# A four-layer graph network on one core: lots of eight tiles in place of lots of four in layers 0, 2 and 3

## The chip, the cores and the metric

One core of a Trainium2 chip. The metric is the device time of the whole kernel in microseconds (us), median of 3 runs.

## The reference

12,500 nodes of 32 features, 200,000 edges sorted by their target node. Each layer normalises the nodes, gathers one row per edge, scales or transforms it, sums by target, and adds a linear result to the nodes.

```
h = relu(layernorm(x));  x = x + L0(h): sum over edges of relu(h[src] + edge_attr), then (h + sum) @ W.T + b
h = relu(layernorm(x));  x = x + L1(h): relational layer with attention (16 bases, 86 relations)
h = relu(layernorm(x));  x = x + L2(h): relu(segment_sum(weight * h[src]) @ W + b)
h = relu(layernorm(x));  x = x + L3(h): segment_sum(h[src]) @ W.T + b
```

## The kernel before

The edges are cut into tiles of 128, one edge per partition. In layers 0, 2 and 3 GpSimd issues an indirect DMA for each tile, which gathers 128 rows of the layer's node table. VectorE makes a one-hot of each edge's place in its block of 128 nodes, and a mask of which of eight neighbouring blocks it belongs to, and spreads the gathered row over the eight blocks by that mask (128x32 becomes 128x256). TensorE multiplies one-hot and spread rows, and so adds them to the sums of all nodes, which stay in PSUM for the whole layer. The work goes round through four lots of buffers, each of four tiles; semaphores per lot order it: ScalarE copies the lot's indices when the lot's last gathers have landed, GpSimd waits for the indices and for the buffer that VectorE frees, VectorE for the landing and for TensorE's use of the lot four lots earlier. Layer 1 has a path of its own, with lots of four.

Of the kernel before, what the change touches and what calls it, by code (L numbers as in the profile page):

```python
# [45 lines left out]
LOTS, HB = 4, 4  # L46
BODY = LOTS * HB
STEPS_N = -(-(EXN + TILES) // BODY) * BODY
STEPS_W = -(-(TILES + EXW) // BODY) * BODY
FIRST = (EXN, 0, EXN, EXN)  # L50
COLS = EXN + STEPS_W
XW = EXN + TILES
LAST_LOTS = -(-((TILES + EXW - 1) % BODY + 1) // HB)
C = tuple(n // BODY for n in (STEPS_W, STEPS_N, STEPS_W, STEPS_W))
BEFORE = tuple(sum(C[:l]) for l in range(5))
MAIN = (N_EDGES // P) // BODY
TAIL = STEPS_W - MAIN * BODY
P1_LOTS = -(-BLOCKS // 4)
# [19 lines left out]
def gnn(nc, x_in, src, dst, edge_attr, etype, weight, W0, b0, eps0, W1, wcomp, wself, A1, A1b, A2, A2b,  # L78
# [11 lines left out]
    with ctx:  # L90
# [29 lines left out]
        lastT = sb("last", [P, 2, COLS], BF16)  # L120
        lastrow = sb("lastrow", [P, LOTS, HB, 2, WB], BF16)
        selfv = sb("selfv", [P, WINW * WB])
# [5 lines left out]
        window = sb("window", [1, STEPS_N], I32)  # L128
        onehot = sb("onehot", [P, LOTS, HB, P])
        msg = sb("msg", [P, LOTS, HB, D])  # L130
        attr = sb("attr", [P, LOTS, HB, D])
        grow = sb("grow", [P, LOTS, HB, D])
        total = sb("total", [P, LOTS, HB, D])
        idx = sb("idx", [P, LOTS, HB], I32)
        iota_i = sb("iota_i", [P, P], I32)
        iota = sb("iota", [P, P])
        iotab = sb("iotab", [P, P], BF16)
        mask = sb("mask", [P, LOTS, HB, WB])
        wmask = sb("wmask", [P, LOTS, HB, WB])
        part_i = sb("part_i", [P, 1], I32)  # L140
# [24 lines left out]
        def region(n, dt=F32):  # L165
# [26 lines left out]

        wmsg = arena[:, P * D:P * D + BODY * WB * D].rearrange("p (h u w f) -> p h u w f", h=LOTS, u=HB, w=WB)
        onehotb = arena[:, P * D + BODY * WB * D:P * D + BODY * (WB * D + P // 2)].bitcast(BF16).rearrange(
            "p (h u n) -> p h u n", h=LOTS, u=HB)

# [116 lines left out]
        def _(sp):  # L313
# [7 lines left out]
            def edge_rows(to, of, shift, there):  # L321
# [14 lines left out]

            sp.dma_start(attrD[0:N_EDGES - MAIN * BODY * P, :], edge_attr[MAIN * BODY * P:N_EDGES, :]
                         ).then_inc(tail_ready, 16)
            at = N_EDGES - MAIN * BODY * P
            sp.dma_start(attrD[at:at + P - HALF, :], edge_attr[0:P - HALF, :]).then_inc(tail_ready, 16)  # L340
# [51 lines left out]
            with sp.Fori(0, MAIN) as i:  # L392
                for k in range(LOTS):
                    sp.wait_ge(row_used[k], i + 1)
                    sp.dma_start(attr[:, k], edge_attr[bass.ds(i * (BODY * P) + k * (HB * P), HB * P), :]
                                 .rearrange("(u p) f -> p u f", p=P)).then_inc(attr_loaded[k], 16)
            sp.wait_ge(tail_ready, 4 * 16)
            with sp.Fori(0, C[0] - MAIN) as i:
                for k in range(LOTS):
                    sp.wait_ge(row_used[k], i + (MAIN + 1))  # L400
                    sp.dma_start(attr[:, k], attrD[bass.ds(i * (BODY * P) + k * (HB * P), HB * P), :]
                                 .rearrange("(u p) f -> p u f", p=P)).then_inc(attr_loaded[k], 16)
# [34 lines left out]
        def _(pool):  # L437
# [44 lines left out]
            for l in range(4):  # L482
# [7 lines left out]
                def body(n, self_loop, lots=LOTS):  # L490

                    for k in range(lots):
                        pool.wait_ge(written[0], written[1])
                        pool.wait_ge(idx_ready[k], n)

                        pool.wait_ge((row_used, row_used, msg_ready, msg_ready)[l][k], n)
                        for u in range(HB):
                            pool.indirect_dma_start(  # L498
                                out=to[:, k, u, :], out_offset=None, in_=tableD[l],
                                in_offset=bass.IndirectOffsetOnAxis(ap=idx[:, k, u:u + 1], axis=0)  # L500
                            ).then_inc(gathered[l][k], 16)
# [21 lines left out]
        def _(act):  # L523
# [34 lines left out]
            def lot(l, i, k):  # L558

                nc.scalar.copy(idx[:, k, :], srcT[:, bass.ds(i * BODY + (FIRST[l] + k * HB), HB)]  # L560
                               ).then_inc(idx_ready[k], 1)
# [47 lines left out]
            def next_lot(l, i, k, end):  # L609

                if end and l != 1 and k >= LAST_LOTS:
                    act.wait_ge(idx_ready[k], BEFORE[l + 1])
                    act.wait_ge(gathered[l][k], i * 64)
                else:
                    act.wait_ge(gathered[l][k], i * 64 + 64)
                if not end:
                    lot(l, i + 1, k)
                elif l < 3:
                    lot(l + 1, 0, k)
# [90 lines left out]
            def body1(i, end):  # L710
                for k in range(LOTS):
# [10 lines left out]
                    if ahead[4]:  # L722
                        selector_distances(*ahead[4])
                    act.wait_ge(away_ready[k], i + 1)
                    act.wait_ge(mm_done[k], i + (BEFORE[1] + 1))
                    nc.scalar.activation(onehot[:, k], away[:, :, :], ACT.Relu, scale=-1.0, bias=ones[:, 0:1]
                                         ).then_inc(onehot_ready[k], 1)
# [30 lines left out]
        def _(dve):  # L758
# [201 lines left out]
            def masks(l, i, k):  # L960

                dve.wait_ge(mm_done[k], i + (BEFORE[l] + 1))
                tt(mask[:, k], iota[:, 0:WB].unsqueeze(1).to_broadcast([P, HB, WB]), per_edge(BLK, i, k), ALU.is_equal  # L963
                   ).then_inc(masked[k], 1)

            def onehots(i, k, to):

                tt(to[:, k], iotab[:, :].unsqueeze(1).to_broadcast([P, HB, P]),  # L968
                   node[:, bass.ds(i * BODY + (EXN + k * HB), HB)].unsqueeze(2).to_broadcast([P, HB, P]), ALU.is_equal)

            def per_edge(v, i, k):
                return tabs[:, v, bass.ds(i * BODY + (EXN + k * HB), HB)].unsqueeze(2).to_broadcast([P, HB, WB])

            def spread(k, rows_, factors):

                tt(wmsg[:, k], rows_[:, k].unsqueeze(2).to_broadcast([P, HB, WB, D]),  # L976
                   factors[:, k].unsqueeze(3).to_broadcast([P, HB, WB, D]), ALU.mult).then_inc(msg_ready[k], 1)

# [10 lines left out]
            def body0(i, lots_):  # L989
                for k in range(lots_):  # L990
                    masks(0, i, k)
                    dve.wait_ge(gathered[0][k], i * 64 + 64)
                    dve.wait_ge(attr_loaded[k], i * 16 + 16)
# [4 lines left out]
                    for a in range(2):  # L998
                        tt(lastrow[:, k, :, a, :], mask[:, k],
                           lastT[:, a, bass.ds(i * BODY + (EXN + k * HB), HB)].unsqueeze(2).to_broadcast([P, HB, WB]),  # L1000
                           ALU.mult)
                    dve.wait_ge(row_used[k], i + 2)
                    for u in range(HB):
                        last = nc.vector.scalar_tensor_tensor(  # L1004
                            wmsg[:, k, u], total[:, k, u].unsqueeze(1).to_broadcast([P, WB, D]), 0.0,
                            mask[:, k, u].unsqueeze(2).to_broadcast([P, WB, D]), ALU.max, ALU.mult)
                    last.then_inc(msg_ready[k], 1)

            wide_layer(0, body0)

# [132 lines left out]
            def body2(i, lots_):  # L1143
                for k in range(lots_):
# [3 lines left out]
                    tt(wmask[:, k], mask[:, k], per_edge(WGT, i, k), ALU.mult).then_inc(weighted[k], 1)  # L1148
                    dve.wait_ge(gathered[2][k], i * 64 + 64)
                    dve.wait_ge(weighted[k], i + 1)  # L1150
# [6 lines left out]
            def body3(i, lots_):  # L1157
                for k in range(lots_):
                    masks(3, i, k)
                    onehots(i, k, onehot)  # L1160
                    dve.wait_ge(gathered[3][k], i * 64 + 64)
                    dve.wait_ge(masked[k], i + (C[0] + C[2] + 1))
# [9 lines left out]
        def _(pe):  # L1172
# [51 lines left out]

            def windows(i, n):

                _, w = nc.values_load_multi_w_load_instructions(
                    window[0:1, bass.ds(i * BODY, n)], engines=(mybir.EngineType.PE,), min_val=0,
                    max_val=(BLOCKS - 1) * D, skip_runtime_bounds_check_because="windows of nodes below N_NODES")
                return w  # L1230

            def scatter(l, i, k, w, of):

                pe.wait_ge(msg_ready[k], i + (BEFORE[l] + 2))
                for u in range(HB):
                    rhs = of[:, k, u] if l == 1 else of[:, k, u].rearrange("p w f -> p (w f)")
                    last = mm(ps[:, bass.ds(w[u], rhs.shape[-1])], onehot[:, k, u, :], rhs, start=False, stop=True,  # L1237
                              skip_group_check=True)
# [6 lines left out]
            def scatters(l):  # L1245
                with pe.Fori(0, C[l] - 1) as i:
                    w = windows(i, BODY)
                    for k in range(LOTS):
                        scatter(l, i, k, w[k * HB:], wmsg)
                w = windows(C[l] - 1, LAST_LOTS * HB)  # L1250
                for k in range(LAST_LOTS):
                    scatter(l, C[l] - 1, k, w[k * HB:], wmsg)

# [77 lines left out]
            def body1(i, end):  # L1331
                w = windows(i, BODY if end else BODY + LOTS * HB)
                for k in range(LOTS):
# [5 lines left out]
            pe.wait_ge(window_loaded, 32)  # L1339
            w = windows(0, LOTS * HB)  # L1340
            for k in range(LOTS):
# [37 lines left out]
```

## Time and profile before

| what | value |
|---|---|
| time, median of 3 runs | 9,606.38 us (9,591.71 to 9,610.01) |
| profiled execution, span | 10,123.5 us |
| GpSimd busy | 7,321.4 us (72%) |
| TensorE matmul busy | 5,683.7 us (56%) |
| VectorE busy | 5,086.5 us (50%) |
| ScalarE busy | 2,257.1 us (22%) |
| chain that ended last | GpSimd 41%, issue 30%, another core or an unknown queue 15%, VectorE 5%, DMA 3% |

The span is that of one execution under the profiler; the time is measured without it. The chain of work that ended last is followed back from the last instruction; "issue" is time in which the engine waited for nothing that the profile shows. A group of instructions is given with its count, its busy time, the mean time of one and the idle time of the engine before them, by what ended it.

### The profile page before, as it was taken

The numbers are of one execution on the slowest core, as the hardware profiler recorded it, in microseconds if no ns is written. First come the engines' busy times: TensorE is split into PE (matmuls) and PEld (weight loads), VectorE is DVE, ScalarE is ACT, GpSimd is POOL, SyncE is SP. The second block draws the span as 40 slices with busy tenths as digits, with TensorE's granted clock in tenths as the row PEclk, the third lists the DMA queues.
The fourth block names the chain that finished last, engine by engine and source line by source line (L and its number), as shares of the span: only waits on it lengthen the run. The fifth ranks groups of instructions, "written<-read, shape, count | busy, mean of one in ns | idle before, by whom it ended". The sixth has DMA issues, their size and how long they took to land.

```text
span 10123.5 us, 102685 instructions
## 1 busy us (share of the span) xinstructions
PE 5683.7 (56%) x23676; PEld 4331.5 (43%) x23677; DVE 5086.5 (50%) x8899; ACT 2257.1 (22%) x5999; POOL 7321.4 (72%) x6541
## 2 busy tenths in 40 slices
PE   4555555555666666666665555555556555555555
PEld 2333333333556556656663333333334333333333
DVE  5555555555677777777775333333333333333333
ACT  0000000002666666767661000000000000000000
POOL 6767776764577777777776777777776777777776
PEclk7767676667555555555555666666666666666666
DMA  3111111112776767766771000000000000000001
GB/s 66 23 21 22 22 22 22 22 22 61 233 208 206 208 203 205 210 202 208 209 211 47 11 11 11 11 11 11 11 11 16 12 11 11 11 11 11 11 11 16
DMA packets 598628, 724.91 MB, mean 72 GB/s; under 512 B 339211, under 2 KB 432395, under 8 KB 595461
## 3 DMA queue, kind: packets, MB, share of 16 engines
q0 software_dynamic: 289664, 543.79, 21.8%
q1 hardware_dynamic: 308937, 180.80, 6.5%
q8 instruction: 12, 0.20, 0.0%
q14 instruction: 15, 0.12, 0.0%
HBM read 684.32 MB, written 40.12 MB: 72 GB/s over the span
## 4 chain that ended last, share of the span: by engine, by line
POOL 41%; issue 30%; another core or an unknown queue 15%; DVE 5%; DMA 3%; ACT 2%; PE 1%; POOLq 0%; SPq 0%; DVEq 0%; ACTq 0%
POOL grow L498 29%; POOL arena L498 11%; DMA grow<-table,idx 2%; DVE arena L976 1%; DVE arena L1004 1%; DMA arena<-table,idx 1%; POOL selfrow L506 1%; ACT arena L719 1%; DVE msg L1108 1%; ACT arena L696 0%; ACT arena L694 0%; DVE arena L968 0%; DVE arena L1102 0%; DVE onehot L968 0%
## 5 line engine op out<-in xcount | busy, mean ns | idle before, releaser
L498 POOL DMA_INDIRECT grow<-table,idx x4728 | 5154.2, 1090 | 1952.4 <-issue 1428.1
L1237 PE MATMUL ps<-arena,onehot 128*128 128x256 f32 x9456 | 3742.3, 556 | 3096.7 <-issue 1354.6
L1237 PEld LDWEIGHTS ps<-arena,onehot 128*128 128x128 f32 x9456 | 2350.3, 272 | 4205.6 <-issue 3789.1
L498 POOL DMA_INDIRECT arena<-table,idx x1664 | 1957.3, 1176 | 720.5 <-issue 507.3
L560 ACT COPY idx<-tabs 128x4 int32 (+1 forms) x1604 | 302.0, 194 | 6801.9 <-DMA grow<-table,idx 6678.0
L1237 PE MATMUL ps<-msg,onehot 128*128 128x32 f32 x3328 | 792.3, 402 | 711.2 <-issue 455.4
L976 DVE TENSOR_TENSOR arena<-grow,mask 128x1024 f32<-128x1024 f32 x394 | 485.7, 1233 | 1232.0 <-DMA grow<-table,idx 1223.8
L1237 PEld LDWEIGHTS ps<-msg,onehot 128*128 128x128 f32 x3328 | 750.7, 330 | 737.8 <-issue 737.5
L976 DVE TENSOR_TENSOR arena<-grow,wmask 128x1024 f32<-128x1024 f32 x394 | 485.9, 1233 | 1084.1 <-DMA grow<-table,idx 1066.6
L1326 PE MATMUL ps<-t,arena 128*128 x3328 | 955.2, 402 | 0.0
L963 DVE TENSOR_TENSOR mask<-iota,tabs 128x32 f32<-128x32 f32 x1182 | 220.0, 186 | 1450.4 <-remote 1330.8
L1326 PEld LDWEIGHTS ps<-t,arena 128*128 128x128 f32 x3328 | 860.0, 318 | 0.0
L968 DVE TENSOR_TENSOR onehot<-iotab,node 128x512 f32<-128x512 bf16 x1182 | 809.3, 685 | 0.0
L1324 PEld LDWEIGHTS ps<-relparts,arena 128*128 128x128 bf16 x4992 | 590.6, 171 | 387.0 <-ACT arena L675 200.2
L1324 PE MATMUL ps<-relparts,arena 128*128 128x48 bf16 x4992 | 510.2, 219 | 355.9 <-ACT arena L675 189.5
L1004 DVE SCALAR_TENSOR_TENSOR arena<-total,mask 128x256 f32<-128x256 f32 x1576 | 566.0, 416 | 23.8 <-issue 18.2
L719 ACT ACTIVATE arena<-iota,tabs 128x128 f32<-128x128 f32 x1664 | 531.7, 393 | 0.0
L1102 DVE TENSOR_TENSOR tT<-arena 128x2048 f32<-128x2048 f32 x208 | 475.0, 2284 | 0.0
L687 ACT ACTIVATE arena<-arena,part 128x1024 f32<-128x1024 bf16 x416 | 472.7, 1136 | 10.5 <-DMA arena<-step_rows 10.2
L1102 DVE TENSOR_TENSOR arena<-arena 128x2048 f32<-128x2048 f32 x208 | 474.9, 2283 | 0.1
L1108 DVE TENSOR_REDUCE msg<-tT 128x128 f32<-128x2048 f32 x208 | 473.9, 2278 | 0.0
L1108 DVE TENSOR_REDUCE msg<-arena 128x128 f32<-128x2048 f32 x208 | 473.3, 2275 | 0.0
(203 smaller groups left out, 3387.4 us busy)
## 6 DMA issues: line engine op xcount, KB each, us to landing
arena<-step_rows SPq DMA_DIRECT2D x416, 256.0 KB
grow<-table,idx POOLq DMA_INDIRECT x4728
arena<-table,idx POOLq DMA_INDIRECT x1664
table<-arena SPq DMA_DIRECT2D x24, 1088.0 KB, 4.7
attr<-in_edge_attr SPq DMA_DIRECT2D x388, 64.0 KB
table<-h SPq DMA_DIRECT2D x18, 256.0 KB, 2.4
edge_rows<-arena SPq DMA_DIRECT2D x1, 2496.0 KB, 8.4
selfrow<-self_loop_table,selfidx POOLq DMA_INDIRECT x98
```

The costliest lines, as they stand in the source:

```text
L498: pool.indirect_dma_start(out=to[:, k, u, :], out_offset=None, in_=tableD[l], in_offset=bass.IndirectOffsetOnAxis(ap=idx[:, k, u:u + 1], a ...
L560: nc.scalar.copy(idx[:, k, :], srcT[:, bass.ds(i * BODY + (FIRST[l] + k * HB), HB)]).then_inc(idx_ready[k], 1)
L687: nc.scalar.activation(off[:, :, :, :], rowb[:, k], ACT.Abs, scale=-1.0, bias=part[:, 0:1]).then_inc(off_ready[k], 1)
L719: last = nc.scalar.activation(away[:, u, :], iota[:, :], ACT.Abs, scale=-1.0, bias=tabs[:, DLOC, bass.ds(i * BODY + (k * HB + u), 1)])
L968: tt(to[:, k], iotab[:, :].unsqueeze(1).to_broadcast([P, HB, P]), node[:, bass.ds(i * BODY + (EXN + k * HB), HB)].unsqueeze(2).to_broadcas ...
L976: tt(wmsg[:, k], rows_[:, k].unsqueeze(2).to_broadcast([P, HB, WB, D]), factors[:, k].unsqueeze(3).to_broadcast([P, HB, WB, D]), ALU.mult) ...
L1004: last = nc.vector.scalar_tensor_tensor(wmsg[:, k, u], total[:, k, u].unsqueeze(1).to_broadcast([P, WB, D]), 0.0, mask[:, k, u].unsqueeze( ...
L1102: tt(prods[k % 2][:, :, :, :], g1[:, k, :, 0:MSG].rearrange("p u (o b) -> p u o b", o=D), coef[:, k].unsqueeze(2).to_broadcast([P, HB, D, ...
L1108: nc.vector.reduce_sum(msg[:, k], prods[k % 2][:, :, :, :], AX.X).then_inc(msg_ready[k], 1)
L1237: last = mm(ps[:, bass.ds(w[u], rhs.shape[-1])], onehot[:, k, u, :], rhs, start=False, stop=True, skip_group_check=True)
L1324: mm(ps7[:, u, :], relT[:, k, u, :], relparts[:, part_, :], start=(part_ == 0), stop=False, skip_group_check=True)
L1326: last = mm(ps7[:, u, BASES:YC], nodeT[:, k, u, :], yf[:, bass.ds(w[u], D)], start=False, stop=True, skip_group_check=True)
```

## The change

Layers 0, 2 and 3 go round through four lots of eight tiles (HW = 8). All buffers of a lot are twice as large; VectorE's spread and one-hot are split into instructions of four tiles each, as large as before. Mask, add and edge transfer work on eight tiles at once. The one-hots of these layers move into the shared arena, for which layer 0 waits once for the step rows (`steps_out`). Layer 1 keeps its lots of four, with its one-hots and messages in the space of the three row buffers.

```diff
 LOTS, HB = 4, 4
-BODY = LOTS * HB
+HW = 8
+BODY, BODYW = LOTS * HB, LOTS * HW
-STEPS_W = -(-(TILES + EXW) // BODY) * BODY
+STEPS_W = -(-(TILES + EXW) // BODYW) * BODYW
-LAST_LOTS = -(-((TILES + EXW - 1) % BODY + 1) // HB)
+LAST_LOTS = -(-((TILES + EXW - 1) % BODYW + 1) // HW)
+TILES_IN = (HW, HB, HW, HW)
...
-        onehot = sb("onehot", [P, LOTS, HB, P])
-        attr = sb("attr", [P, LOTS, HB, D])
-        grow = sb("grow", [P, LOTS, HB, D])
-        total = sb("total", [P, LOTS, HB, D])
-        idx = sb("idx", [P, LOTS, HB], I32)
+        lanes = sb("lanes", [P, 3 * BODYW * D])
+        attr, grow, total = (lanes[:, a * BODYW * D:(a + 1) * BODYW * D].rearrange("p (h u f) -> p h u f", h=LOTS, u=HW)
+                             for a in range(3))
+        idx = sb("idx", [P, LOTS, HW], I32)
...
-                        for u in range(HB):
+                        for u in range(TILES_IN[l]):
                             pool.indirect_dma_start(
                                 out=to[:, k, u, :], out_offset=None, in_=tableD[l],
...
             def onehots(i, k, to):
-                tt(to[:, k], iotab[:, :].unsqueeze(1).to_broadcast([P, HB, P]),
-                   node[:, bass.ds(i * BODY + (EXN + k * HB), HB)].unsqueeze(2).to_broadcast([P, HB, P]), ALU.is_equal)
+                for u in range(0, HW, 4):
+                    tt(to[:, k, u:u + 4], iotab[:, :].unsqueeze(1).to_broadcast([P, 4, P]),
+                       node[:, bass.ds(i * BODYW + (EXN + k * HW + u), 4)].unsqueeze(2).to_broadcast([P, 4, P]),
+                       ALU.is_equal)
...
             def spread(k, rows_, factors):
-                tt(wmsg[:, k], rows_[:, k].unsqueeze(2).to_broadcast([P, HB, WB, D]),
-                   factors[:, k].unsqueeze(3).to_broadcast([P, HB, WB, D]), ALU.mult).then_inc(msg_ready[k], 1)
+                for u in range(0, HW, 4):
+                    four = slice(u, u + 4)
+                    last = tt(wmsg[:, k, four], rows_[:, k, four].unsqueeze(2).to_broadcast([P, 4, WB, D]),
+                              factors[:, k, four].unsqueeze(3).to_broadcast([P, 4, WB, D]), ALU.mult)
+                last.then_inc(msg_ready[k], 1)
...
-                    dve.wait_ge(gathered[0][k], i * 64 + 64)
+                    dve.wait_ge(gathered[0][k], i * (16 * HW) + 16 * HW)
...
+            dve.wait_ge(steps_out, 12 * 16)
             wide_layer(0, body0)
...
             def scatters(l):
                 with pe.Fori(0, C[l] - 1) as i:
-                    w = windows(i, BODY)
+                    w = windows(i, BODYW, BODYW)
                     for k in range(LOTS):
-                        scatter(l, i, k, w[k * HB:], wmsg)
+                        scatter(l, i, k, w[k * HW:], wmsg)
```

## Rows read from the trace of the kernel before

**Rows 1.** The costliest groups of the page: GpSimd's gathers of layers 0, 2, 3.

```profile
L498 POOL DMA_INDIRECT grow<-table,idx x4728 | 5154.2, 1090 | 1952.4 <-issue 1428.1
```

**Rows 2.** Timeline in layer 3: start and length in us, engine, line, operation.

```profile
8561.75 1.23 DVE L976 TENSOR_TENSOR arena<-grow,mask 128x1024 f32<-128x1024 f32 x1 [4.06 <-DMA grow<-table,idx]
8561.86 1.94 POOL L498 DMA_INDIRECT grow<-table,idx  x1 [0.30 <-issue]
...
8567.84 1.27 DVE L976 TENSOR_TENSOR arena<-grow,mask 128x1024 f32<-128x1024 f32 x1 [4.15 <-DMA grow<-table,idx]
8567.85 0.94 POOL L498 DMA_INDIRECT grow<-table,idx  x1 [0.30 <-issue]
```

**Rows 3.** Groups of instructions between 7,700 and 10,050 us (layer 3).

```profile
L498 POOL DMA_INDIRECT grow<-table,idx x1572 | 1744.6, 1110 | 605.0 <-issue 475.6 <-DVE arena L976 84.5 <-DMA table<-h 45.0
```

More of the change, by code:

```diff
@@ L52 @@
 XW = EXN + TILES
-LAST_LOTS = -(-((TILES + EXW - 1) % BODY + 1) // HB)
-C = tuple(n // BODY for n in (STEPS_W, STEPS_N, STEPS_W, STEPS_W))
+LAST_LOTS = -(-((TILES + EXW - 1) % BODYW + 1) // HW)
+TILES_IN = (HW, HB, HW, HW)
+C = (STEPS_W // BODYW, STEPS_N // BODY, STEPS_W // BODYW, STEPS_W // BODYW)
 BEFORE = tuple(sum(C[:l]) for l in range(5))
-MAIN = (N_EDGES // P) // BODY
-TAIL = STEPS_W - MAIN * BODY
+MAIN = (N_EDGES // P) // BODYW
+TAIL = STEPS_W - MAIN * BODYW
 P1_LOTS = -(-BLOCKS // 4)
@@ L120, in gnn @@
         lastT = sb("last", [P, 2, COLS], BF16)
-        lastrow = sb("lastrow", [P, LOTS, HB, 2, WB], BF16)
+        lastrow = sb("lastrow", [P, LOTS, HW, 2, WB], BF16)
         selfv = sb("selfv", [P, WINW * WB])
@@ L128, in gnn @@
         window = sb("window", [1, STEPS_N], I32)
-        onehot = sb("onehot", [P, LOTS, HB, P])
-        msg = sb("msg", [P, LOTS, HB, D])
-        attr = sb("attr", [P, LOTS, HB, D])
-        grow = sb("grow", [P, LOTS, HB, D])
-        total = sb("total", [P, LOTS, HB, D])
-        idx = sb("idx", [P, LOTS, HB], I32)
+        lanes = sb("lanes", [P, 3 * BODYW * D])
+        attr, grow, total = (lanes[:, a * BODYW * D:(a + 1) * BODYW * D].rearrange("p (h u f) -> p h u f", h=LOTS, u=HW)
+                             for a in range(3))
+        onehot1 = lanes[:, 0:BODY * P].rearrange("p (h u n) -> p h u n", h=LOTS, u=HB)
+        msg = lanes[:, BODY * P:BODY * (P + D)].rearrange("p (h u f) -> p h u f", h=LOTS, u=HB)
+        idx = sb("idx", [P, LOTS, HW], I32)
         iota_i = sb("iota_i", [P, P], I32)
@@ L137, in gnn @@
         iotab = sb("iotab", [P, P], BF16)
-        mask = sb("mask", [P, LOTS, HB, WB])
-        wmask = sb("wmask", [P, LOTS, HB, WB])
+        mask = sb("mask", [P, LOTS, HW, WB])
+        wmask = sb("wmask", [P, LOTS, HW, WB])
         part_i = sb("part_i", [P, 1], I32)
@@ L191, in gnn @@
         used[0] = 0
-        wmsg = arena[:, P * D:P * D + BODY * WB * D].rearrange("p (h u w f) -> p h u w f", h=LOTS, u=HB, w=WB)
-        onehotb = arena[:, P * D + BODY * WB * D:P * D + BODY * (WB * D + P // 2)].bitcast(BF16).rearrange(
-            "p (h u n) -> p h u n", h=LOTS, u=HB)
+        wide0 = P * D
+        wide1 = wide0 + BODYW * WB * D
+        wide2 = wide1 + BODYW * P // 2
+        wmsg = arena[:, wide0:wide1].rearrange("p (h u w f) -> p h u w f", h=LOTS, u=HW, w=WB)
+        onehotb = arena[:, wide1:wide2].bitcast(BF16).rearrange("p (h u n) -> p h u n", h=LOTS, u=HW)
+        onehot = arena[:, wide2:wide2 + BODYW * P].rearrange("p (h u n) -> p h u n", h=LOTS, u=HW)
         g1 = region(LOTS * HB * ROW1).rearrange("p (h u f) -> p h u f", h=LOTS, u=HB)
@@ L335, in _ @@
             edge_rows(rows[:, :, RWGT, :], weight, 0, kinds_loaded)
-            sp.dma_start(attrD[0:N_EDGES - MAIN * BODY * P, :], edge_attr[MAIN * BODY * P:N_EDGES, :]
+            sp.dma_start(attrD[0:N_EDGES - MAIN * BODYW * P, :], edge_attr[MAIN * BODYW * P:N_EDGES, :]
                          ).then_inc(tail_ready, 16)
-            at = N_EDGES - MAIN * BODY * P
+            at = N_EDGES - MAIN * BODYW * P
             sp.dma_start(attrD[at:at + P - HALF, :], edge_attr[0:P - HALF, :]).then_inc(tail_ready, 16)
@@ L394, in _ @@
                     sp.wait_ge(row_used[k], i + 1)
-                    sp.dma_start(attr[:, k], edge_attr[bass.ds(i * (BODY * P) + k * (HB * P), HB * P), :]
+                    sp.dma_start(attr[:, k], edge_attr[bass.ds(i * (BODYW * P) + k * (HW * P), HW * P), :]
                                  .rearrange("(u p) f -> p u f", p=P)).then_inc(attr_loaded[k], 16)
@@ L400, in _ @@
                     sp.wait_ge(row_used[k], i + (MAIN + 1))
-                    sp.dma_start(attr[:, k], attrD[bass.ds(i * (BODY * P) + k * (HB * P), HB * P), :]
+                    sp.dma_start(attr[:, k], attrD[bass.ds(i * (BODYW * P) + k * (HW * P), HW * P), :]
                                  .rearrange("(u p) f -> p u f", p=P)).then_inc(attr_loaded[k], 16)
@@ L558, in lot @@
             def lot(l, i, k):
-                nc.scalar.copy(idx[:, k, :], srcT[:, bass.ds(i * BODY + (FIRST[l] + k * HB), HB)]
+                n = TILES_IN[l]
+                nc.scalar.copy(idx[:, k, 0:n], srcT[:, bass.ds(i * (LOTS * n) + (FIRST[l] + k * n), n)]
                                ).then_inc(idx_ready[k], 1)
@@ L612, in next_lot @@
                     act.wait_ge(idx_ready[k], BEFORE[l + 1])
-                    act.wait_ge(gathered[l][k], i * 64)
+                    act.wait_ge(gathered[l][k], i * (16 * TILES_IN[l]))
                 else:
-                    act.wait_ge(gathered[l][k], i * 64 + 64)
+                    act.wait_ge(gathered[l][k], i * (16 * TILES_IN[l]) + 16 * TILES_IN[l])
                 if not end:
@@ L725, in body1 @@
                     act.wait_ge(mm_done[k], i + (BEFORE[1] + 1))
-                    nc.scalar.activation(onehot[:, k], away[:, :, :], ACT.Relu, scale=-1.0, bias=ones[:, 0:1]
+                    nc.scalar.activation(onehot1[:, k], away[:, :, :], ACT.Relu, scale=-1.0, bias=ones[:, 0:1]
                                          ).then_inc(onehot_ready[k], 1)
@@ L962, in masks @@
                 dve.wait_ge(mm_done[k], i + (BEFORE[l] + 1))
-                tt(mask[:, k], iota[:, 0:WB].unsqueeze(1).to_broadcast([P, HB, WB]), per_edge(BLK, i, k), ALU.is_equal
+                tt(mask[:, k], iota[:, 0:WB].unsqueeze(1).to_broadcast([P, HW, WB]), per_edge(BLK, i, k), ALU.is_equal
                    ).then_inc(masked[k], 1)
             def onehots(i, k, to):
-                tt(to[:, k], iotab[:, :].unsqueeze(1).to_broadcast([P, HB, P]),
-                   node[:, bass.ds(i * BODY + (EXN + k * HB), HB)].unsqueeze(2).to_broadcast([P, HB, P]), ALU.is_equal)
+                for u in range(0, HW, 4):
+                    tt(to[:, k, u:u + 4], iotab[:, :].unsqueeze(1).to_broadcast([P, 4, P]),
+                       node[:, bass.ds(i * BODYW + (EXN + k * HW + u), 4)].unsqueeze(2).to_broadcast([P, 4, P]),
+                       ALU.is_equal)
             def per_edge(v, i, k):
-                return tabs[:, v, bass.ds(i * BODY + (EXN + k * HB), HB)].unsqueeze(2).to_broadcast([P, HB, WB])
+                return tabs[:, v, bass.ds(i * BODYW + (EXN + k * HW), HW)].unsqueeze(2).to_broadcast([P, HW, WB])
             def spread(k, rows_, factors):
-                tt(wmsg[:, k], rows_[:, k].unsqueeze(2).to_broadcast([P, HB, WB, D]),
-                   factors[:, k].unsqueeze(3).to_broadcast([P, HB, WB, D]), ALU.mult).then_inc(msg_ready[k], 1)
+                for u in range(0, HW, 4):
[3 more added lines that the diff above has]
+                last.then_inc(msg_ready[k], 1)
             def wide_layer(l, body):
@@ L999, in body0 @@
                         tt(lastrow[:, k, :, a, :], mask[:, k],
-                           lastT[:, a, bass.ds(i * BODY + (EXN + k * HB), HB)].unsqueeze(2).to_broadcast([P, HB, WB]),
+                           lastT[:, a, bass.ds(i * BODYW + (EXN + k * HW), HW)].unsqueeze(2).to_broadcast([P, HW, WB]),
                            ALU.mult)
                     dve.wait_ge(row_used[k], i + 2)
-                    for u in range(HB):
+                    for u in range(HW):
                         last = nc.vector.scalar_tensor_tensor(
@@ L1148, in body2 @@
                     tt(wmask[:, k], mask[:, k], per_edge(WGT, i, k), ALU.mult).then_inc(weighted[k], 1)
-                    dve.wait_ge(gathered[2][k], i * 64 + 64)
+                    dve.wait_ge(gathered[2][k], i * (16 * HW) + 16 * HW)
                     dve.wait_ge(weighted[k], i + 1)
@@ L1160, in body3 @@
                     onehots(i, k, onehot)
-                    dve.wait_ge(gathered[3][k], i * 64 + 64)
+                    dve.wait_ge(gathered[3][k], i * (16 * HW) + 16 * HW)
                     dve.wait_ge(masked[k], i + (C[0] + C[2] + 1))
@@ L1223, in clear, with windows @@
                        skip_group_check=True)
-            def windows(i, n):
+            def windows(i, n, body):
                 _, w = nc.values_load_multi_w_load_instructions(
-                    window[0:1, bass.ds(i * BODY, n)], engines=(mybir.EngineType.PE,), min_val=0,
+                    window[0:1, bass.ds(i * body, n)], engines=(mybir.EngineType.PE,), min_val=0,
                     max_val=(BLOCKS - 1) * D, skip_runtime_bounds_check_because="windows of nodes below N_NODES")
@@ L1234, in scatter @@
                 pe.wait_ge(msg_ready[k], i + (BEFORE[l] + 2))
-                for u in range(HB):
+                for u in range(TILES_IN[l]):
                     rhs = of[:, k, u] if l == 1 else of[:, k, u].rearrange("p w f -> p (w f)")
-                    last = mm(ps[:, bass.ds(w[u], rhs.shape[-1])], onehot[:, k, u, :], rhs, start=False, stop=True,
+                    last = mm(ps[:, bass.ds(w[u], rhs.shape[-1])], (onehot1 if l == 1 else onehot)[:, k, u, :], rhs, start=False, stop=True,
                               skip_group_check=True)
@@ L1246, in scatters @@
                 with pe.Fori(0, C[l] - 1) as i:
-                    w = windows(i, BODY)
+                    w = windows(i, BODYW, BODYW)
                     for k in range(LOTS):
-                        scatter(l, i, k, w[k * HB:], wmsg)
-                w = windows(C[l] - 1, LAST_LOTS * HB)
+                        scatter(l, i, k, w[k * HW:], wmsg)
+                w = windows(C[l] - 1, LAST_LOTS * HW, BODYW)
                 for k in range(LAST_LOTS):
-                    scatter(l, C[l] - 1, k, w[k * HB:], wmsg)
+                    scatter(l, C[l] - 1, k, w[k * HW:], wmsg)
             def transposes(of, b):
@@ L1331, in body1 @@
             def body1(i, end):
-                w = windows(i, BODY if end else BODY + LOTS * HB)
+                w = windows(i, BODY if end else BODY + LOTS * HB, BODY)
                 for k in range(LOTS):
@@ L1339, in _ @@
             pe.wait_ge(window_loaded, 32)
-            w = windows(0, LOTS * HB)
+            w = windows(0, LOTS * HB, BODY)
             for k in range(LOTS):
```

## Prediction

> Where the change acts, in layers 0, 2 and 3, the kernel is bound by GpSimd, which issues one gather per tile: 4,728 of them, 1,090 ns each, and 0.30 us of issue after each [rows 1]. In layer 3 that is 1,744.6 + 475.6 us out of about 2,350; only 84.5 us are waits for a buffer that VectorE had not freed [rows 3]. VectorE and TensorE are idle half of the time.
>
> The number of gathers, of tiles and of one-hots stays the same (1,576 gathers a layer). Two things move.
>
> First, deeper buffers: GpSimd may run 32 tiles ahead and not 16, so the waits for VectorE can go: in the three layers at most 1,952.4 - 1,428.1 = 524 us, less the waits for the tables (45 us in layer 3) [rows 1, 3]. But the profiled execution is 517 us longer than the timed one, and I take most of these stalls to be the profile's own; I count 30 us.
>
> Second, the gathers' own length. A free gather takes 0.94 us. One that starts 0.11 us into VectorE's spread takes 1.94: it is held until the spread ends. One that starts within 0.01 us of the spread's start is not held [rows 2]. The mean of 1,110 ns in layer 3 so holds (1,110 - 940) x 8 = 1.36 us of collisions for eight tiles [rows 3]. With lots of eight, the landing that sets off the spread comes once per eight gathers; two spreads then run back to back. One gather is held by about 1.0 us, the next starts as the second spread ends, and a later one may lose 0.2 us to a one-hot: 1.2 us, 0.16 us saved over 3 x 197 lots, about 95 us. Longer drains give back some 15 us at three layer ends. What remains is 110 us: 9,500 us; I shade it to 9,530.
>
> The strongest way to slower: both spreads hold a gather for 1.0 us each, so 2.0 us per eight and not 1.36, which over layers 2 and 3 is 0.64 x 394 = 250 us, and the time is 9,860 us.
>
> I predict 9,530 us, between 9,330 and 9,680; faster by over 0.2% with a chance of 0.58, within 0.2% 0.17, slower 0.25.

## The result, and the profile after

The changed kernel takes 9,438.71 us (median of 4 runs, 9,433.54 to 9,442.11), the kernel before 9,608.19 us. The ratio is 0.9825, 95% interval 0.9804 to 0.9846: 169 us faster.

The first trace of the kernel before, which the prediction's rows come from, is of a disturbed execution (10,123.5 us); where two traces are compared below, unless said otherwise, the one of the kernel before is a second one, told under the first experiment, that spans 9,600.0 us.

The page of the changed kernel: span, busy times, and the gathers of layers 0, 2 and 3, which answer to [rows 1].

```profile
span 9440.0 us, 94747 instructions
...
PE 5532.4 (59%) x23676; PEld 4438.1 (47%) x23677; DVE 4925.3 (52%) x7530; ACT 2151.6 (23%) x5411; POOL 7129.4 (76%) x6541
...
POOL 67%; issue 27%; DMA 2%; DVE 2%; PE 1%; POOLq 0%; ACT 0%; DVEq 0%; SPq 0%; ACTq 0%
...
L503 POOL DMA_INDIRECT lanes<-table,idx x4728 | 4946.6, 1046 | 1534.5 <-issue 1440.7
```

GpSimd is busy for 76% of the span, as much as in the second trace of the kernel before (7,252.7 us of 9,600.0), and GpSimd with its issue time makes 94% of the chain that ended last. Its 1,534.5 us of idle time are 1,440.7 of issue and the waits for the tables; none is for VectorE.

Groups of instructions of the changed kernel's GpSimd in layer 2 (5,020 to 7,200 us), which answer to no row above, and in layer 3 (7,235 to 9,412 us), which answer to [rows 3].

```profile
L503 POOL DMA_INDIRECT lanes<-table,idx x1576 | 1689.2, 1072 | 530.2 <-issue 480.1 <-DMA table<-h 50.0
...
L503 POOL DMA_INDIRECT lanes<-table,idx x1576 | 1689.3, 1072 | 523.9 <-issue 480.2 <-DMA table<-h 43.8
```

The mean gather is 1,072 ns where [rows 3] had 1,110. The 84.5 us of waits for VectorE in [rows 3] are not there; the second trace of the kernel before has none either.

Timeline of the changed kernel in layer 3, which answers to [rows 2]: start and length in us, engine, line, operation ("x2" is two instructions back to back).

```profile
7942.86 2.36 DVE L986 TENSOR_TENSOR arena<-lanes,mask 128x1024 f32<-128x1024 f32 x2 [7.33 <-DMA lanes<-table,idx]
7942.97 1.94 POOL L503 DMA_INDIRECT lanes<-table,idx  x1 [0.31 <-issue]
7945.14 0.21 DVE L969 TENSOR_TENSOR mask<-iota,tabs 128x64 f32<-128x64 f32 x1
7945.21 0.97 POOL L503 DMA_INDIRECT lanes<-table,idx  x1 [0.30 <-issue]
7945.28 1.28 DVE L975 TENSOR_TENSOR arena<-iotab,node 128x512 f32<-128x512 bf16 x2
...
7946.48 0.94 POOL L503 DMA_INDIRECT lanes<-table,idx  x1 [0.30 <-issue]
...
7953.96 2.42 DVE L986 TENSOR_TENSOR arena<-lanes,mask 128x1024 f32<-128x1024 f32 x2 [7.40 <-DMA lanes<-table,idx]
7953.98 0.95 POOL L503 DMA_INDIRECT lanes<-table,idx  x1 [0.30 <-issue]
7955.23 1.95 POOL L503 DMA_INDIRECT lanes<-table,idx  x1 [0.30 <-issue]
```

Both kinds of lot are here. At 7,942.97 the gather starts 0.11 us into the pair of spreads and takes 1.94 us instead of 0.94: it is held. The next starts at 7,945.21, as the pair ends, and takes 0.97. At 7,953.98 the gather starts 0.02 us after the pair and passes; then the next one, at 7,955.23, falls into the second spread and is held for 1.0 us. Either way a lot of eight loses one gather's hold, not two.

The start of layer 0 in the changed kernel, where one gather is held much longer:

```profile
101.78 0.41 DVE L1005 TENSOR_TENSOR lanes<-lanes 128x256 f32<-128x256 f32 x1
101.84 12.50 POOL L503 DMA_INDIRECT lanes<-table,idx  x1 [0.30 <-issue]
...
113.31 0.21 DVE L969 TENSOR_TENSOR mask<-iota,tabs 128x64 f32<-128x64 f32 x1
```

VectorE works without a pause from the first to the last of these rows, on two lots that had landed; the gather, the 32nd of the layer, ends 0.82 us after that stretch.

### The profile page after: what moved, and what is told of

Same layout as the page of the kernel before. It is cut to its first block, busy times and chain, and to the rows that moved or that the text cites. A ratio compares the mean times of both kernels' runs of the same rounds, so it can differ in the third digit from the quotient of the medians.

```text
span 9440.0 us, 94747 instructions
## 1 busy us (share of the span) xinstructions
PE 5532.4 (59%) x23676; PEld 4438.1 (47%) x23677; DVE 4925.3 (52%) x7530; ACT 2151.6 (23%) x5411; POOL 7129.4 (76%) x6541
## 4 chain that ended last, share of the span: by engine, by line
POOL 67%; issue 27%; DMA 2%; DVE 2%; PE 1%; POOLq 0%; ACT 0%; DVEq 0%; SPq 0%; ACTq 0%
POOL lanes L503 51%; POOL arena L503 15%; DMA arena<-table,idx 2%; POOL selfrow L511 2%; DVE arena L1114 0%; POOLq L501 0%; PE ps L1320 0%; DVE arena L1094 0%; PE ps L1319 0%; POOLq L521 0%; DMA x<-in_x 0%; PE ps L1289 0%; PE ps L1285 0%; PE ps L1249 0%; DVE arena L1075 0%
## 5 line engine op out<-in xcount | busy, mean ns | idle before, releaser
L503 POOL DMA_INDIRECT lanes<-table,idx x4728 | 4946.6, 1046 | 1534.5 <-issue 1440.7
L1249 PE MATMUL ps<-arena 128*128 128x256 f32 x9456 | 3641.8, 555 | 2732.1 <-DVE arena L986 2024.3
L1249 PEld LDWEIGHTS ps<-arena 128*128 128x128 f32 x9456 | 2462.6, 282 | 3628.2 <-issue 3162.3
L1249 PE MATMUL ps<-lanes 128*128 128x32 f32 x3328 | 791.6, 402 | 1025.7 <-DVE lanes L1120 1025.7
L1249 PEld LDWEIGHTS ps<-lanes 128*128 128x128 f32 x3328 | 750.3, 330 | 1052.9 <-issue 1052.9
L986 DVE TENSOR_TENSOR arena<-lanes,wmask 128x1024 f32<-128x1024 f32 x394 | 467.3, 1227 | 1413.8 <-DMA lanes<-table,idx 1413.8
L975 DVE TENSOR_TENSOR arena<-iotab,node 128x512 f32<-128x512 bf16 (+1 forms) x1576 | 1002.8, 687 | 0.0
L1015 DVE SCALAR_TENSOR_TENSOR arena<-lanes,mask 128x256 f32<-128x256 f32 x1576 | 543.8, 412 | 0.0
L1120 DVE TENSOR_REDUCE lanes<-tT 128x128 f32<-128x2048 f32 x208 | 474.1, 2279 | 0.0
L1120 DVE TENSOR_REDUCE lanes<-arena 128x128 f32<-128x2048 f32 x208 | 473.4, 2276 | 0.0
```

Of the source, the lines that this page charges most:

```text
L503: pool.indirect_dma_start(out=to[:, k, u, :], out_offset=None, in_=tableD[l], in_offset=bass.IndirectOffsetOnAxis(ap=idx[:, k, u:u + 1], a ...
L975: tt(to[:, k, u:u + 4], iotab[:, :].unsqueeze(1).to_broadcast([P, 4, P]), node[:, bass.ds(i * BODYW + (EXN + k * HW + u), 4)].unsqueeze(2) ...
L986: last = tt(wmsg[:, k, four], rows_[:, k, four].unsqueeze(2).to_broadcast([P, 4, WB, D]), factors[:, k, four].unsqueeze(3).to_broadcast([P ...
L1015: last = nc.vector.scalar_tensor_tensor(wmsg[:, k, u], total[:, k, u].unsqueeze(1).to_broadcast([P, WB, D]), 0.0, mask[:, k, u].unsqueeze( ...
L1120: nc.vector.reduce_sum(msg[:, k], prods[k % 2][:, :, :, :], AX.X).then_inc(msg_ready[k], 1)
L1249: last = mm(ps[:, bass.ds(w[u], rhs.shape[-1])], (onehot1 if l == 1 else onehot)[:, k, u, :], rhs, start=False, stop=True, skip_group_chec ...
```

## Experiments

**Theory A**: the gain is fewer held gathers in layers 2 and 3, since a landing sets off VectorE's spreads once per eight gathers. **Theory B**, the rival: the gain is waits for buffers, which the deeper lots remove.

### The kernel before, traced again

No edit.

> The kernel before, unchanged, to have a trace of it whose span lies by its timed 9,608 us (the first trace spans 10,123.5 us). Theory A (the gain is fewer held gathers): the span is near 9,610 us, GpSimd hardly waits for VectorE (under 40 us in layers 0, 2 and 3 together), and gathers over 0.95 us hold about 500 us in layers 2 and 3, against 392 us in the changed kernel. Theory B (the gain is waits for buffers that the deeper lots remove): GpSimd waits 120 us or more for VectorE in these three layers also at this span, and the held time is within 40 us of the changed kernel's.

It took 9,602.16 us in one run, with a span of 9,600.0. GpSimd's waits in layer 0 (50 to 2,200 us: total in us, times, longest), and in layers 2 and 3 (5,010 to 9,600 us; the 0.3 us under issue is the pause before every gather):

```profile
POOL grow L498 <- issue: 479.4, 1573, 0.3
...
POOL grow L498 <- DVE total L994: 22.9, 3, 22.3
...
POOL grow L498 <- issue: 960.0, 3150, 0.3
POOL grow L498 <- DMA table<-h: 94.9, 2, 50.0
```

Groups of the same trace in layer 2 (5,050 to 7,300 us) and layer 3 (7,330 to 9,575 us):

```profile
L498 POOL DMA_INDIRECT grow<-table,idx x1576 | 1752.2, 1112 | 530.0 <-issue 480.0 <-DMA table<-h 50.0
...
L498 POOL DMA_INDIRECT grow<-table,idx x1576 | 1754.3, 1113 | 525.0 <-issue 480.0 <-DMA table<-h 45.0
```

In layers 2 and 3 there is no wait for VectorE at all that deeper buffers could remove; issue and table waits are those of the changed kernel within 2 us. The gathers of the kernel before are longer: 1,752.2 - 1,689.2 = 63.0 us in layer 2 and 1,754.3 - 1,689.3 = 65.0 us in layer 3, together 128 of the 160 us between the two spans. Counted in the timeline, 271 of layer 3's 394 lots of four hold a gather for more than 0.35 us (the others pass), against 193 of 197 lots of eight in the changed kernel. Theory A fits; theory B is left with the one wait of 22.3 us at the start of layer 0. Layer 0's groups, in the kernel before (50 to 2,200 us) and in the changed one (50 to 2,180 us):

```profile
L498 POOL DMA_INDIRECT grow<-table,idx x1576 | 1570.5, 997 | 502.3 <-issue 479.4 <-DVE total L994 22.9
...
L503 POOL DMA_INDIRECT lanes<-table,idx x1576 | 1568.1, 995 | 480.4 <-issue 480.4
```

### Lots of eight, a landing per four

In layers 2 and 3 the two spreads of a lot each wait for their own four gathers (counted on semaphores that layers 0 and 1 have done with); lots, buffers and depths stay.

```diff
-                    dve.wait_ge(gathered[3][k], i * (16 * HW) + 16 * HW)
                     dve.wait_ge(masked[k], i + (C[0] + C[2] + 1))
-                    spread(k, grow, mask)
+                    spread(3, i, k, grow, mask)
...
                 for u in range(0, HW, 4):
+                    dve.wait_ge((first_half, gathered)[u // 4][l][k], i * 64 + (64 if u else 64 + half_base(l, k)))
                     four = slice(u, u + 4)
```

> The changed kernel, but in layers 2 and 3 each of the two spreads of a lot waits for its own four gathers alone, so that a landing sets off a spread once per four gathers again; the lots, the buffers and all depths stay at eight tiles. Theory A: held time in layers 2 and 3 rises from 392 us to that of the kernel before, 500 us or more (at most 788 x 0.98 = 770), and the time from 9,439 to about 9,550 us (up to 9,800). Theory B: the depth is untouched, so the time stays within 20 us of 9,439.

It took 9,586.33 us (10 runs), beside 9,579.69 us for the kernel before on the same chip: ratio 0.9999, interval 0.9981 to 1.0018. (That is 28 us below the kernel before in the first comparison; the changed kernel itself was not timed again there.) Groups of its layers 2 (5,020 to 7,300 us) and 3 (7,318 to 9,560 us), and its timeline in layer 3:

```profile
L509 POOL DMA_INDIRECT lanes<-table,idx x1576 | 1773.5, 1125 | 529.9 <-issue 479.8 <-DMA table<-h 50.0
...
L509 POOL DMA_INDIRECT lanes<-table,idx x1576 | 1754.5, 1113 | 521.0 <-issue 479.8 <-DMA table<-h 41.2
```

```profile
8011.45 1.22 DVE L997 TENSOR_TENSOR arena<-lanes,mask 128x1024 f32<-128x1024 f32 x1 [3.47 <-DMA lanes<-table,idx]
8011.59 1.90 POOL L509 DMA_INDIRECT lanes<-table,idx  x1 [0.30 <-issue]
...
8017.41 1.23 DVE L997 TENSOR_TENSOR arena<-lanes,mask 128x1024 f32<-128x1024 f32 x1 [4.74 <-DMA lanes<-table,idx]
8017.53 1.92 POOL L509 DMA_INDIRECT lanes<-table,idx  x1 [0.30 <-issue]
```

In time, all of the gain is gone, with every buffer as deep as in the changed kernel. In the lot shown the two halves hold a gather each; over layer 3, 254 of 394 halves hold one, where 271 of 394 lots of four did. The gathers' busy time is (1,773.5 - 1,689.2) + (1,754.5 - 1,689.3) = 149.5 us above the changed kernel's, where the spans differ by 9,586.9 - 9,440.0 = 146.9 us. Theory B asked for 9,439 us within 20 and falls, for layers 2 and 3. That the total comes out so near to the kernel before is partly chance: layer 0 keeps its own gain (its gathers span 2,039.5 us, against 2,072.5 in the kernel before), and layer 2's gathers are busy 21 us longer than in the kernel before (1,773.5 against 1,752.2); layer 3's are the same (1,754.5 and 1,754.3).

### Another instruction for the spread, in the kernel before and in the changed one

```diff
-                tt(wmsg[:, k], rows_[:, k].unsqueeze(2).to_broadcast([P, HB, WB, D]),
-                   factors[:, k].unsqueeze(3).to_broadcast([P, HB, WB, D]), ALU.mult).then_inc(msg_ready[k], 1)
+                for u in range(HB):
+                    last = nc.vector.scalar_tensor_tensor(
+                        wmsg[:, k, u], rows_[:, k, u].unsqueeze(1).to_broadcast([P, WB, D]), 1.0,
+                        factors[:, k, u].unsqueeze(2).to_broadcast([P, WB, D]), ALU.mult, ALU.mult)
+                last.then_inc(msg_ready[k], 1)
```

This is the edit of the kernel before; the changed kernel has the same over `range(HW)`.

> The kernel before, but the spread of layers 2 and 3 is done by one scalar_tensor_tensor per tile (0.36 us each in layer 0) and not by one tensor_tensor per four tiles (1.23 us). In layer 0 the gathers that ran beside that instruction took 0.94 to 1.06 us. Theory A: the holds of about 500 us in layers 2 and 3 go down to 60 us or less, and the time from 9,608 to about 9,150 us. Theory B: VectorE works 0.2 us more per lot and frees no buffer earlier; the time stays at 9,608 us or rises.

> The changed kernel with the same exchange of the spread in layers 2 and 3. Theory A: the 392 us of holds go down to 50 us or less, the time from 9,439 to about 9,090 us, and the two kernels with this spread lie nearer to each other than 168 us, by the about 110 us of holds that lots of eight no longer save in layers 2 and 3; what stays between them is layer 0. Theory B: 9,439 us or more, and 168 us or more below the kernel before with the same spread.

The kernel before with this spread took 9,442.35 us (ratio to the kernel before 0.9853, 0.9819 to 0.9887), the changed one 9,404.87 us (0.9809, 0.9773 to 0.9844). Groups in layer 3 of the first (7,236 to 9,400 us), then its timeline:

```profile
L498 POOL DMA_INDIRECT grow<-table,idx x1576 | 1674.1, 1062 | 519.9 <-issue 401.6 <-DVE arena L977 78.3 <-DMA table<-h 40.0
```

```profile
8002.23 1.43 DVE L977 SCALAR_TENSOR_TENSOR arena<-grow,mask 128x256 f32<-128x256 f32 x4 [3.47 <-DMA grow<-table,idx]
8002.39 1.09 POOL L498 DMA_INDIRECT grow<-table,idx  x1 [0.30 <-issue]
8003.58 0.18 DVE L963 TENSOR_TENSOR mask<-iota,tabs 128x32 f32<-128x32 f32 x1
8003.68 0.68 DVE L968 TENSOR_TENSOR onehot<-iotab,node 128x512 f32<-128x512 bf16 x1
8003.78 1.41 POOL L498 DMA_INDIRECT grow<-table,idx  x1 [0.30 <-DVE arena L977]
```

And of the changed kernel with it, groups in layer 3 (7,226 to 9,380 us) and timeline:

```profile
L503 POOL DMA_INDIRECT lanes<-table,idx x1576 | 1663.0, 1055 | 524.1 <-issue 479.9 <-DMA table<-h 44.1
```

```profile
7904.59 2.77 DVE L985 SCALAR_TENSOR_TENSOR arena<-lanes,mask 128x256 f32<-128x256 f32 x8 [5.98 <-DMA lanes<-table,idx]
7904.72 1.12 POOL L503 DMA_INDIRECT lanes<-table,idx  x1 [0.30 <-issue]
...
7907.42 1.28 DVE L975 TENSOR_TENSOR arena<-iotab,node 128x512 f32<-128x512 bf16 x2
7907.48 2.04 POOL L503 DMA_INDIRECT lanes<-table,idx  x1 [0.30 <-issue]
```

Theory A's sizes are missed: 9,150 and 9,090 us were expected. The 1-us holds by the spread do go (the gather beside it takes 1.09 or 1.12 us). The 78.3 us that the first group puts down to VectorE are no longer waits: with issue they make 479.9 us, the same 0.30 us before each gather. But the chain of VectorE's work then meets GpSimd at another place, and the one-hots hold a gather in their turn: 1.41 us beside one one-hot at 8,003.78, and 2.04 us beside the two at 7,907.48. So only 1,754.3 - 1,674.1 = 80.2 us of layer 3's gathers are saved in the kernel before. The other half of the expectation holds: the two kernels now lie 9,442.35 - 9,404.87 = 37 us apart and not 169, with their lots still of four and of eight tiles. Theory B wanted 168 or more.

## Why the prediction was right in its direction and too small

The main cause of the measured gain is that fewer gathers are held by VectorE's spreads in layers 2 and 3; a gather is held when it starts just after a spread and so takes up to 2.0 us instead of 0.94. Between a second trace of the kernel before, which spans 9,600.0 us where the page above spans 10,123.5, and that of the changed kernel, of 9,440.0, the busy time of the gathers of these two layers falls by 63.0 + 65.0 = 128 us of 160, at equal issue time. When the changed kernel kept its lots of eight and all its buffers, and only let each group of four landings set off its own spread again, the time went back to that of the kernel before (9,586.33 us, ratio 0.9999, 0.9981 to 1.0018), and the gathers of these layers were busy 149.5 us longer than in the changed kernel. The number of tiles that one landing releases is the cause in these layers, not the depth of the buffers. What the prediction had wrong is the size of that saving, below: it set too much aside for the one-hots.

- **GpSimd's gathers bound layers 0, 2 and 3.** Right. In these two traces it issues without a pause in layers 2 and 3 but for the table waits, 44 to 50 us each, and 0.30 us per gather. With only the landings regrouped, gathers that took 149.5 us longer made the span 146.9 us longer.

- **A gather that starts shortly after a spread is held until that ends; two spreads back to back hold one gather.** Right, and this carries the result. In layer 3 of the kernel before, the gather that started next after a spread's start was held in 271 of 394 lots, about 70%, each time for about 1.0 us; in nearly all other lots a gather had started less than 0.05 us after the spread, or 0.1 us or less ahead of it, and passed. In the changed kernel nearly every lot of eight holds one (193 of 197), but none holds two. That is 1.4 holds per eight tiles before (2 x 271 / 394) and 1.0 after.

- **The size: 1.36 us of holds per eight tiles before and 1.2 after, 0.16 saved.** This is the step that failed. Before, it is (1,113 - 944) x 8 = 1.35 us; after, (1,072 - 947) x 8 = 1.0 us, with the median gather of each trace as the free length. The 0.2 us set aside for a one-hot that holds a later gather was too much: the gather that starts as the pair of spreads ends takes 0.97 us. So the saving, 0.32 to 0.33 us, is twice the 0.16 us that was forecast per lot. The forecast then counted it over all three layers, as 95 us; over the two layers it would have been 63, and they gave 128. Layer 0, whose spread is another instruction, hardly adds to it: its gathers take 1,570.5 us before and 1,568.1 after. Past its first 45 gathers it saves 12.5 us (1,519.8 and 1,507.4); at its start it loses 10, because one gather takes 12.5 us there, held under VectorE's work on two lots without a pause.

- **Deeper buffers count for 30 us, because most of the 524 us of waits were the profile's own.** Right that they were the profile's own; the number is near by luck, for it was a round allowance and the place was not named. The second trace of the kernel before has no wait for VectorE in layers 2 and 3, and 22.9 us in layer 0. They are in the main one wait: GpSimd has filled 16 tiles while VectorE still prepares the tables, and stands for 22.3 us. With 32 tiles it runs on, and layer 0's gathers span 2,048.2 us and not 2,072.5. No run undid the depth of layer 0 alone; this part rests on the traces. Of the 160 us between the two traces these 24 and the 128 leave 8, in layer 1: its gathers span 2,731.7 and 2,723.4 us, and 2,728.1 to 2,733.2 in the traces of the three variants, which leave layer 1 alone, so that no cause is shown for them.

- **Longer drains give back 15 us.** Too much. From the last gather to the end of the kernel it is 30.6 us before and 31.8 after, and between layers the gathers' pauses differ by 1.2 us at most.

- **The shading from 9,500 to 9,530 us.** It went the wrong way: the sum gave 110 us of gain, the shading left 80, and 169 were measured (9,439 us, inside the range). Of the 89 us that it missed, 33 lie in the size and its layers, 30 in the shading and about 14 in the drains.

- **The way to slower, two holds per lot of eight.** It did not come in any lot of layers 2 and 3: the gather that is released at the end of the first spread lasts until the second is nearly over, and the next one starts behind it. In the changed kernel a spread's pair takes 2.36 us, and a gather held at its start takes 1.94 us and 0.30 of issue behind that, 0.11 + 1.94 + 0.30 = 2.35.

The Trainium skill (SBUF — State Buffer, section "SBUF: two separate sides") states that VectorE and GpSimd share a pair of SBUF ports as a lock, which a VectorE operation with two SBUF inputs takes against a GpSimd operation that reads SBUF, and that who comes second waits. The traces agree as far as a held gather is concerned, whose indices lie in SBUF: 0.94 us free, 1.94 behind a spread's start. They differ in the other direction: in layer 3 of the kernel before, a spread that started up to 0.1 us after a gather took 1.22 to 1.26 us (62 of them), and one beside whose start a gather began within 0.04 us took 1.26 to 1.30, not 0.94 us more than its 1.23. That the hold is this lock is not shown by any run.

What stays open is why VectorE's start falls just before or just after a gather's. The spread is released by a landing, and the nearest gather nearly always starts between 0.1 us before it and 0.25 after it; this was not steered here.

## What to carry to other kernels

Where GpSimd's gathers are the bound, count the held ones before counting the waits: here the mean of 1,113 ns against a median of 944 was time under VectorE's spreads. VectorE work that a landing sets off met the next gather at nearly the same moment each time, so one pair of spreads per eight gathers lost less than two single ones, with every spread instruction unchanged. Whether longer bursts would lose less still was not tried. Removing the instruction that holds a gather can expose the next one in the burst: with the spread exchanged for one scalar_tensor_tensor per tile, two thirds of the held time stayed (366 of 531 us above 0.944 us a gather in layers 2 and 3 of the kernel before), now largely under the one-hots (243 us).

## What the runs showed of the hardware that was not expected

- The edge is sharp. In layer 3 of the kernel before, gathers that started up to 0.04 us after a spread ran their free 0.94 us beside it, and those that started 0.05 to 0.23 us after it were held and ended 0.82 us after the spread.
- One spread after another lets a gather through at the boundary (1.94 us for a gather beside a pair of 2.36 us), but two one-hots back to back did not: the gather that started 0.06 us into a pair of 1.28 us ended 0.82 us after the pair (2.04 us in all). At the start of layer 0 in the changed kernel a gather stayed held through 11.7 us of VectorE work without a pause, with several kinds of instruction in it, and ended 0.82 us after that. No run here says why.
- One scalar_tensor_tensor per tile, 0.36 us each, cost a gather less: 1.09 us beside a row of four, 1.12 beside a row of eight, as if it were held to the end of the one at work only (it ended a median of 0.82 us after that one).
